# The fourth group of a norm's transposes is written to a bank of its own

### What does this kernel compute?

```python
k = (k @ fk1_w.T + fk1_b) * (k @ fk2_w.T + fk2_b)     # q likewise
kv = exclusive_cumsum(einsum('bhncd,bhnce->bhnde', kc, vc))
s = where(tril, einsum('bhncd,bhnmd->bhncm', qc, kc), 0)
o = einsum(qc, kv) + einsum(s, vc)
attn = (o * rsqrt(mean(o*o) + EPS) * norm_w) @ wo.T
weight = einsum('oin,n->oi', sigmoid(pweight) - sigmoid(nweight), exps * sigmoid(mask)) * scale
x = x + layernorm(attn(layernorm(x)))
x = x + layernorm(layernorm(x) @ weight.T + bias)
```

### What was edited?

Two tuples of banks take the place of one: in prefix tiles (and at the start) the fourth group goes to pk, in own tiles to ps. It no longer waits for the first group's low half, but for the last reader of the bank that it writes. The next writers of pk and ps get a wait for the low halves of the norm, and ScalarE and VectorE read the fourth group from the new bank.

```diff
-        TR = (PF[0], PF[1], PX, PF[0])
+        TR_EARLY, TR_OWN = (PF[0], PF[1], PX, PK), (PF[0], PF[1], PX, PS)
...
-            def transposes(src, parity_before):
+            def transposes(src, own):
                 nonlocal n_ln
                 base = n_ln
                 tensor.wait_ge(ln_x, base // 4 + 1)
                 tensor.wait_ge(fm_x, n_map)
                 tensor.wait_ge(ln_lo, base)
-                if parity_before:
+                if own:
                     tensor.wait_ge(wt_ev, 16 * n_ins)
+                banks = TR_OWN if own else TR_EARLY
                 for grp in range(4):
                     if grp == 2:
                         tensor.wait_ge(sta, n_kv)
                         tensor.wait_ge(kts_lo, n_kt)
                     if grp == 3:
-                        tensor.wait_ge(ln_lo, base + 1)
+                        if own:
+                            tensor.wait_ge(sc_m, n_kv - 64)
+                        else:
+                            tensor.wait_ge(ks_lo, n_key)
                     for j in range(4):
                         at = (grp * 4 + j) * 128
-                        e = tensor.transpose(TR[grp][:, j * 128:(j + 1) * 128],
+                        e = tensor.transpose(banks[grp][:, j * 128:(j + 1) * 128],
                                              src[:, at:at + 128], id128f[:])
                     e.then_inc(ln_tr, 1)
                 n_ln += 4
...
                     tensor.wait_ge(ks_lo, s)
+                    tensor.wait_ge(ln_lo, n_ln)
                     for j in range(4):
                         projection(PK, take("k", h * 4 + j), j, lh, ll)
+                    n_key = s + 1
...
                         tensor.wait_ge(vf_lo, min(f, 60))
+                        tensor.wait_ge(ln_lo, n_ln)
                         tensor.wait_ge(sc_m, min(f, 64))
...
                     tensor.wait_ge(sc_m, i)
+                    tensor.wait_ge(ln_lo, n_ln)
...
-            def norm_high(t, tb):
+            def norm_high(t, tb, banks):
...
-                                TR[grp].rearrange("p (j c) -> p j c", j=4)).then_inc(ln_hi, 1)
+                                banks[grp].rearrange("p (j c) -> p j c", j=4)).then_inc(ln_hi, 1)
```

More of the change, by code:

```diff
@@ L519, in _ @@
             n_ins = 0
+            n_key = 0
             def mm3(out, lT_hi, lT_lo, r_hi, r_lo, start, stop):
@@ L912, in _ @@
                 if tb > 0:
-                    norm_high(0, tb - 1)
+                    norm_high(0, tb - 1, TR_EARLY)
             own = [n for n in range(len(SELF_BEFORE) - 1) if SELF[n]]
@@ L925, in _ @@
                 if 0 <= s < NPS and h in PT_AT:
-                    norm_high(t + 1, PT_AT[h])
+                    norm_high(t + 1, PT_AT[h], TR_EARLY)
                 if q == 3:
@@ L969, in window @@
                 if t >= 1 and hs in T3_AT:
-                    norm_high(t - 1, T3_AT[hs])
+                    norm_high(t - 1, T3_AT[hs], TR_OWN)
                 if t < 3 and hs in T1_AT:
-                    norm_high(t + 1, T1_AT[hs])
+                    norm_high(t + 1, T1_AT[hs], TR_OWN)
             for f in range(NFS + TAIL):
@@ L1088, in normalise, with norm_low @@
                                             OP.subtract, OP.mult)
-            def norm_low(t, tb):
+            def norm_low(t, tb, banks):
                 nonlocal n_ln
@@ L1098, in norm_low @@
                     low(lo[:, grp * 4:(grp + 1) * 4, :],
-                        TR[grp].rearrange("p (j c) -> p j c", j=4),
+                        banks[grp].rearrange("p (j c) -> p j c", j=4),
                         hi[:, grp * 4:(grp + 1) * 4, :]).then_inc(ln_lo, 1)
@@ L1213, in _ @@
                 if tb > 0:
-                    norm_low(0, tb - 1)
+                    norm_low(0, tb - 1, TR_EARLY)
             own = [n for n in range(len(SELF_BEFORE) - 1) if SELF[n]]
@@ L1237, in _ @@
                 if 0 <= s < NPS and h in PT_AT:
-                    norm_low(t + 1, PT_AT[h])
+                    norm_low(t + 1, PT_AT[h], TR_EARLY)
                 if q == 3:
@@ L1319, in window @@
                 if t >= 1 and hs in T3_AT:
-                    norm_low(t - 1, T3_AT[hs])
+                    norm_low(t - 1, T3_AT[hs], TR_OWN)
                 if t < 3 and hs in T1_AT:
-                    norm_low(t + 1, T1_AT[hs])
+                    norm_low(t + 1, T1_AT[hs], TR_OWN)
             def product(i, q):
```

### What does the profiler show before the change?

The page is one execution under the profiler, slowest core; times in us unless marked ns, Lnnn a source line. Parts: engine busy times, 40 slices in busy tenths (PEclk is TensorE's granted clock), DMA queues, the critical chain, the costliest instruction groups (busy, mean ns, idle before and its releaser), DMA issues.

```text
span 5600.2 us, 79117 instructions; the slowest of 8 cores (5572.4 to 5600.2 us)
## 1 busy us (share of the span) xinstructions
PE 5300.6 (95%) x27699; PEld 2635.7 (47%) x28224; DVE 2104.3 (38%) x3491; ACT 1226.3 (22%) x1833; POOL 272.1 (5%) x485
## 2 busy tenths in 40 slices
PE   7999999999999999999999999999999999998775
PEld 3544544444445554444455544445554444554332
DVE  4655645555544554132153213214330422332121
ACT  2333323323323433111022101102220111221000
POOL 1221001010000000000000000000000000000000
PEclk9999999999999999999999999999999999999887
DMA  7988778777777877354465535456553535642332
GB/s 231 288 250 244 230 215 247 213 230 235 216 231 234 240 230 209 113 169 130 145 210 178 172 115 177 121 151 209 181 168 114 182 117 156 199 150 74 104 94 94
DMA packets 426769, 1016.90 MB, mean 182 GB/s; under 512 B 46962, under 2 KB 47218, under 8 KB 397716
## 3 DMA queue, kind: packets, MB, share of 16 engines
q1 hardware_dynamic: 360772, 662.86, 39.6%
q0 software_dynamic: 64608, 348.23, 19.7%
q10 hardware_dynamic: 1008, 0.73, 0.1%
HBM read 894.19 MB, written 117.45 MB: 181 GB/s over the span
## 4 chain that ended last, share of the span: by engine, by line
PE 87%; DVE 5%; DMA 4%; issue 2%; ACT 1%; DVEq 1%; POOL 0%; ACTq 0%; POOLq 0%; SPq 0%
PE pk L523 8%; PE pk L524 8%; PE pk L522 8%; PE pv L523 6%; PE pq L522 6%; PE pq L523 5%; PE pq L524 5%; PE pv L524 5%; PE pv L522 5%; PE pf L522 3%; PE pf L523 3%; PE pf L524 3%; PE po L524 2%; PE po L522 2%; PE po L523 2%; PE ps L524 2%
## 5 line engine op out<-in xcount | busy, mean ns | idle before, releaser
L523 PE MATMUL pk<-ln_l,ring 128*128 128x512 bf16 x2028 | 771.1, 380 | 20.6 <-DVE v_l L1069 15.1
L524 PE MATMUL pk<-ln_h,ring 128*128 128x512 bf16 x2040 | 775.2, 380 | 1.1
L522 PE MATMUL pk<-ln_h,ring 128*128 128x512 bf16 x1942 | 738.0, 380 | 0.4
L1076 DVE BATCH_NORM_STATS2 mv<-abuf 128x6 f32<-128x512 f32 x192 | 118.5, 680 | 1411.2 <-ACT abuf L1053 1370.1
L523 PE MATMUL pv<-ring,ln_h 128*128 128x512 bf16 x1357 | 516.4, 381 | 12.9 <-DVE ring L1112 6.4
L524 PE MATMUL pv<-ring,ln_l 128*128 128x512 bf16 x1289 | 490.6, 381 | 0.2
L522 PE MATMUL pv<-ring,ln_h 128*128 128x512 bf16 x1237 | 470.6, 380 | 4.9 <-DMA ring<-sc_wv 2.2
L522 PE MATMUL pq<-ln_h,ring 128*128 128x512 bf16 x1019 | 386.2, 379 | 10.1 <-DMA ring<-sc_wq 8.0
L523 PE MATMUL pq<-ln_l,ring 128*128 128x512 bf16 x1017 | 385.4, 379 | 0.3
L524 PE MATMUL pq<-ln_h,ring 128*128 128x512 bf16 x986 | 373.7, 379 | 0.4
L522 PEld LDWEIGHTS pk<-ln_h,ring 128*128 128x128 bf16 x2048 | 200.8, 98 | 243.7 <-issue 17.2
(11 more groups left out here) (292 smaller groups left out, 9363.7 us busy)
## 6 DMA issues: line engine op xcount, KB each, us to landing
ring<-sc_wv SPq DMA_DIRECT2D x1168, 256.0 KB, 3.5
ring<-sc_wk SPq DMA_DIRECT2D x448, 256.0 KB, 3.6
ring<-sc_wq SPq DMA_DIRECT2D x256, 256.0 KB, 3.2
ring<-sc_wo SPq DMA_DIRECT2D x256, 256.0 KB, 2.6
ring<-sc_wf SPq DMA_DIRECT2D x256, 256.0 KB, 2.6
abuf<-pw POOLq DMA_DIRECT2D x45, 1024.0 KB, 11.2
abuf<-nw POOLq DMA_DIRECT2D x45, 1024.0 KB, 12.4
xs<-xo POOLq DMA_DIRECT2D x28, 1024.0 KB, 8.6
```

The costliest lines, as they stand in the source:

```text
L522: tensor.matmul(out, lT_hi, r_hi, start=start, stop=False)
L523: tensor.matmul(out, lT_hi, r_lo, start=False, stop=False)
L524: return tensor.matmul(out, lT_lo, r_hi, start=False, stop=stop)
L1076: vector.bn_stats(mv[:, j * 6:(j + 1) * 6], src[:, j * 512:(j + 1) * 512])
```

### How fast was the old version?

| what | value |
|---|---|
| time, median of 3 runs | 5590.67 us (5582.52 to 5597.91) |
| time of the profiled execution | 5602.05 us |
| its span, slowest core (core 0) | 5600.2 us |
| spans of the 8 cores | 5572.4 to 5600.2 us |
| mean granted TensorE clock, core 0 | 0.979 |
| busy: TensorE matmul / VectorE / ScalarE | 5300.6 / 2104.3 / 1226.3 us (95 / 38 / 22%) |
| chain that ended last, by engine | PE 87%, DVE 5%, DMA 4%, issue 2%, ACT 1% |

### What was expected?

TensorE was taken to bound the kernel where the change acts; 2 (start) + 33 + 6 (middle sets) + 1 (last tile) = 42 us at most, less 4 for other waits, gives 38: 5590.7 to about 5553 us, range 5539 to 5574.

### Did it help?

The edit saved 0.75% of the run time.

The changed kernel takes 5547.96 and 5549.97 us in its two timed runs against 5582.5 to 5597.9 us before (median 5591.5): ratio 0.9925, 95% interval 0.9901 to 0.9949, about 42 us or 0.75% faster.

A forecast was written before the change was run, and what follows sets the result against it.

The forecast's parts named there:

- The wait ends earlier because its replacement always comes first in VectorE's order: Fourth transpose group: its new wait, for last keys' eviction or last scores' masking, always ends before the old one (47.5 us).
- The added waits repeat one that is already made: Ahead of key projection and scores: added low-half waits repeat one the feature map just before already makes; no size given.
- A set loses 0.9 us, not the 0.74 that its row lists: Each transpose set: fourth group could start at about 2499.7, not 2500.59; some 0.15 us more than listed, 6 us in all.
- 2 us from the start, 1 from the last tile: First 100 us and last tile, where TensorE depends on VectorE's normalising: gains of only 2 us and perhaps 1 us.
- 33 + 6 us from the 40 sets in the middle: Some 40 middle sets: 33.1 us of listed waits removed, plus 6 us from some 0.15 us more per set.
- 4 us off for other waits that grow: Other TensorE waits, such as the low halves' 2.3 us before a bias matmul, grow in return: 4 us taken off.
- 42 us at most: Whole kernel: upper bound on the gain, summed as 2 + 33 + 6 + 1 us.
- the 38 us: Whole kernel: predicted gain, the 42 us bound less 4 us for other waits, from 5590.7 to about 5553 us.
- The strongest way to the other side: stalls that come back before the next feature map, and a lower clock for a TensorE that rests less: Next feature map and TensorE clock: slowest core ends near 5610 us; chance 0.02 for slower by over 0.3%.

### Why was the prediction right, and where its sum fell short?

The prediction was 5553 us with 5539 to 5574; measured were 5548 and 5550. The main cause of the outcome: TensorE, which is busy 95% of the time, no longer stands in each of some 40 sets of transposes until VectorE has read the first bank. With the separate banks kept and the old wait put back, 45.9 us of that wait returned on the slowest core and the kernel took 5609 us in one run, beside 5597 to 5601 for the kernel before: no gain is left without removing the wait.

- *The wait ends earlier because its replacement always comes first in VectorE's order.* Right: 47.5 us in 45 waits became 12.4 us in 3, all in the first 100 us, and no wait for the keys' or the scores' low half took its place.
- *The added waits repeat one that is already made.* Right as far as it can be seen: without them the kernel took 5553.5 and 5559.3 us, not less than with them.
- *A set loses 0.9 us, not the 0.74 that its row lists.* Right: 2.68 us became 1.75 in a prefix tile, and 1.74 in an own tile. What isn't in the row is the overlap that the wait takes away: the third group's row lasts 0.60 us to its modelled end, and transposes that follow without a wait start 0.43 us after its start, before that end.
- *2 us from the start, 1 from the last tile.* A little low: 3.4 and 2.4 us on the median core. VectorE sets the pace in both, but it too stood waiting for the fourth group, and that went.
- *33 + 6 us from the 40 sets in the middle.* The own tiles came out near the sum (24 sets: 18.7 us of waits in the trace and 0.15 more each is 22.3; measured 23.1, and 24.1 with the own tiles changed alone), but partly by luck: slow matmuls in a lowered clock grew by 2.7 us and a wait for the values' low half by some 3.4, while TensorE's waits for weights from memory there happened to shrink from 8.0 to 5.6 us (means of 8 cores). The prefix tiles did not: 16 sets with 14.4 us of waits give 16.8 by the same sum, and the stage shrank by 22.2. Set against each other gap by gap over the 28,224 weight loads that both traces issue in the same order (mean of 8 cores; a stall is a gap over 0.3 us longer than the shortest usual one), the prefix stage has 20.1 us less of stalls and 3.1 us less of slow matmuls in a lowered clock. The slow matmuls had no term in the sum, in either stage.
- *4 us off for other waits that grow.* Right in size and not on the wait that was named: the wait before the bias matmul is about as it was, while the key projection's for the values' low half, some 14 us in 3 waits, grew by 3.0 to 3.7 us on each core. VectorE runs through two norms ahead of each of the three waits and gains only some 0.4 us in each norm from an earlier fourth group, so TensorE, which saves 0.93 us in each, stands the rest of it, about 1.2 us per wait.
- *42 us at most.* As a bound this step most likely failed, and the 38 us were on the low side. The median core of the profiled executions gained 51 us (5592.0 to 5540.9). By how much is less sure: the timed ratio gives 42 us, with an interval of 28 to 55, and the median core of four other runs of the kernel before lay at 5581.7 to 5591.6 us, that of the second run after at 5538.1. What the sum missed is stalls: the prefix tiles gave 20.1 us of them where it has 16.8, and the start and the last tile gave 3.4 and 2.4 where it has 2 and 1. The clock is not what it missed, since its parts in the prefix and the own tiles nearly cancel.
- *The strongest way to the other side: stalls that come back before the next feature map, and a lower clock for a TensorE that rests less.* No wait before a feature map grew; the 3.4 us that came back are the key projection's, for the values. The clock went both ways. In the prefix tiles TensorE lost less to it (4.3 us by the granted clock before, 0 after, mean of 8 cores), in the own tiles more (22.6 before, 26.7 after; a part of this falls into the waits themselves, so that matmuls slowed by only 2.7 us). 3.0 us of that rise stand at its three waits for the values' low half, which took 4.4 to 5.2 us each before and 5.3 to 6.4 after. Over the whole the two cancel: mean granted clock 0.977 to 0.981 on the cores of before, 0.978 to 0.981 after.

The Trainium skill, Perfetto Trace Analysis, section Optimization Strategy, says that the same gap repeating on the engine that should be saturated can mean that there isn't enough SBUF or PSUM for the next tile, its number of buffers for one. The trace agrees: in the own tiles 24 waits of 0.78 us on average, all for the reader of the one bank that a set uses twice. The same page, section Matmuls, asks that independent groups rotate through different banks so that eviction overlaps the next group. With four banks for four groups the overlap is whole here, and the run with the old wait on the new banks shows that the rotation is worth nothing while the semaphore still names the old reader.

### What carries over to other kernels?

A short wait that repeats on the engine that bounds the kernel is worth its row plus the overlap with the matmul before it that it takes away (here 0.93 us for 0.74), times its count, as long as nothing behind it waits for a second engine that doesn't speed up. A bank can be borrowed where its last reader already stands ahead, in the reader's own order, of the work that would be waited for anyway; then the new wait is free and can be checked from the program order alone. Split such a sum by stage, and look in each whether long stalls go with a lower granted clock: where they shrink, slow matmuls can go with them, and where a bounding engine now comes earlier to a wait that didn't move, the stall grows and takes clock. Here the two came to +4.3 and -4.1 us, so that the granted clock gave nothing over the whole.

### What did the runs show of the hardware?

Stalls of about two microseconds around a set of transposes can cost more than themselves. Before the change a prefix-stage set that stood 1.98 and 0.47 us was followed by matmuls 0.43 us apart in place of 0.22 (1.2 in place of 2.4 GHz), and the 20 us stretch had a granted clock of 0.91: 1.8 us more. Sets that stood only the usual 0.74 us were never followed by a fall in the prefix stage; of the 24 sets there that took 4.0 us or more from the first transpose to the next matmul, 19 had one within them or just behind. The eight cores lost 0 to 9.0 us in this way in the prefix stage before, and none after.

A longer wait goes with a larger loss. In the own tiles before the change, TensorE's 24 waits of 4.4 to 5.2 us for the values' low half went with a loss of some 1.7 us of clock in 14 cases and some 3.4 in 10; after it, the same 24 waits took 5.3 to 6.4 us and all went with the larger loss. With the change in the own tiles alone it was 23 of 24. No run here changed the length of one stall and nothing else, so how long a stall may be before the clock falls stays open.
